# Moving the bias accumulator of a gated cross-attention block from PSUM to SBUF, and giving the freed PSUM bank to the transposes

## The chip, the cores and the metric

One NeuronCore of a Trainium2 chip runs the whole kernel. The metric is the device time of one execution in microseconds (us); the kernel before takes 1290.39 us (median of 3 runs, 1290.06 to 1290.54). Everything is float32.

## What is computed

```python
x = layernorm(x)                      # 16 sequences of 128 tokens, width 128
for i in range(4):                    # four layers
    # bias of each sequence: a small network on dist, the same for all heads
    hbias   = relu(dist[..., None] @ Wth + bth)        # 32 hidden units
    qs_bias = (hbias @ Wto + bto)[..., 0]
    logits  = k . q / 8 + mask + qs_bias               # 16 heads of 64
    x = x + softmax(logits) @ v @ Wo                   # k, v from ctx
    x = x + relu(norm(x) @ Wf1 + bf1) @ Wf2 + bf2
x = x_in + tanh(g_xattn) * norm(x)
# then one stage F: 16-head self attention of width 8, plus a top-2 of 8 mixture of experts
out = x + tanh(g_ffn) * F(layernorm(x))
```

## The kernel before

A *unit* is one sequence in one layer; there are 64, in groups of 4 (`GROUP`). Each engine has its own program, written out by hand in `step(g, i)` (one step per unit), and waits on semaphores; each engine executes its own program strictly in order. A step overlaps parts of neighbouring units: keys, values and queries of the next one, scores and softmax of the current one, output projection and the small feed-forward network of the previous ones. `walk_all` runs these steps for all 16 groups and then the steps of stage F.

**The bias.** The bias of a whole group (128 partitions x 512 columns) is made during the four steps of the group ahead of it. Of the 32 hidden units 24 go this way: ScalarE computes `relu_z` (L672), VectorE adds `weight * relu_z` to the accumulator `bias_acc` in `term` (L826 to L840; the first term of a group is the `tensor_scalar` at L836, all others the `scalar_tensor_tensor` at L839). `TERM_PLAN` says how many terms stand at each of five places of a step, for steps 0 to 3 of a group: [0,2,1,1,1], [1,2,1,1,1], [1,2,1,1,1], [1,2,2,1,1]. The other 8 units are GpSimd's: `product` (L1303), `clamp` (L1312) and `add` (L1326), two of each per step. `finish_bias` (L875) adds both sums into `bias` at the end of a group's last step. The first group's terms (26 on VectorE) stand ahead of the first scores. The last group has no successor, so its steps hold no terms.

**The softmax.** TensorE writes scores into the banks L0 and L1; VectorE adds the bias and takes the row limit (L887, `score_quad`); ScalarE takes the exponential (L690); VectorE takes the reciprocal of the sums (L895, `inverse`); GpSimd multiplies (L1287, `norm`); TensorE transposes the result into bank T0 (L429, `turn`); ScalarE (L697) and VectorE (L928) copy it by turns to SBUF (`keep_turned`): quads 0 and 2 of a unit are ScalarE's, 1 and 3 VectorE's. With a single bank each `turn` waits for the copy of the quad before it.

**The norms.** VectorE takes moments (L907, L909), GpSimd the square root (L1282, `root`), VectorE the reciprocal and the normalised rows `h` (L914, L916, L922), TensorE transposes them. GpSimd also adds `xb` (L1364). In GpSimd's step the order is root of the next unit, norm of quad 3 of the previous unit, product, clamp, norm 0, add, product, norm 1, clamp, add, norm 2, root, xb.

PSUM has eight banks of 128 x 512 floats: L0, L1, T0, ACC (the accumulator), O, M0, M1, M2. In stage F, which has no bias accumulator, T0 and ACC already take the transposes by turns (L580), and at the start, T0 and O do (L400).

Of the kernel before, what the change touches and what calls it, by code (L numbers as in the profile page):

```python
# [22 lines left out]
P = 128  # L23
# [6 lines left out]
GROUP = 4  # L30
# [70 lines left out]
def wait(eng, sem, value):  # L101

    if value < 1:
        return
    eng.wait_ge(sem, value)
# [17 lines left out]
def after(g, i, per, k=0):  # L123

    return g * (GROUP * per) + (i * per + k + 1)


def block_program(nc, x, ctx_in, dist, mask, g_xattn, g_ffn, Wq, Wk, Wv, Wo, Wth, bth, Wto, bto,
                  Wf1, bf1, Wf2, bf2, W_qkv, b_qkv, W_gate, b_gate, W_experts, b_experts, out):
    with ExitStack() as stack:  # L130
        def sb(name, shape, dt=F32):
            return stack.enter_context(nc.sbuf_tensor(name, shape, dt))

        def sem(name):
            return stack.enter_context(nc.semaphore(name))


        ident = sb("ident", [P, P])
# [4 lines left out]
        ctxT_all = sb("ctxT_all", [P, BATCHES, P])  # L143
# [17 lines left out]
        clamp_in = sb("clamp_in", [P, 2, GROUP * P])  # L161
        clamped = sb("clamped", [P, 2, GROUP * P])
        pool_acc = sb("pool_acc", [P, GROUP, P])
        bias = sb("bias", [P, GROUP, P])
        h = sb("h", [P, 2, P])
        hT = sb("hT", [P, 2, P])
# [11 lines left out]
        c_raw = score[:, :, :, :].rearrange("p q m t -> p (q m) t")  # L178
        nmax = sb("nmax", [P, QUADS, 4])
        prob = sb("prob", [P, QUADS, 4, P])  # L180
        rsum = sb("rsum", [P, QUADS, 4])
        rinv = sb("rinv", [P, QUADS, 4])
        probT = sb("probT", [P, QUADS, 4 * P])
# [41 lines left out]
        def bank(name):  # L225
            return stack.enter_context(nc.psum_tensor(name, [P, 512], F32))

        L = [bank("L0"), bank("L1")]
        T, bias_acc = [bank("T0")], bank("ACC")
        O = bank("O")  # L230
        M0, M1, M2 = bank("M0"), bank("M1"), bank("M2")

# [4 lines left out]
        cT_done, cT_kept = sem("cT_done"), sem("cT_kept")  # L237
# [12 lines left out]
        pT_even, pT_odd = sem("pT_even"), sem("pT_odd")  # L250
# [8 lines left out]
        fqk, fmax, fexp, fT, fT_kept, fpv, fsums, fatt = [sem("f_" + n) for n in ("qk", "max", "exp", "T", "T_kept", "pv", "sums", "att")]  # L259
# [131 lines left out]
        def _(pe):  # L391
# [4 lines left out]
            for n in range(BATCHES // 4):  # L396

                wait(pe, cT_kept, n - 1)
                for m in range(4):
                    last = nc.tensor.transpose((O if n % 2 else T[0])[:, m * P:(m + 1) * P], c_raw[:, 4 * n + m, :], ident[:, :])  # L400
                last.then_inc(cT_done, 1)
            pe.wait_ge(cT_kept, 4)

# [17 lines left out]
            def turn(g, i, c):  # L421

                pe.wait_ge(normed, after(g, i, 4, c))
                if c % 2:
                    wait(pe, pT_even, after(g, i, 2, c // 2))
                else:
                    wait(pe, pT_odd, after(g, i, 2, c // 2 - 1))
                for m in range(4):
                    last = nc.tensor.transpose(T[0][:, m * P:(m + 1) * P], prob[:, c, m, :], ident[:, :])  # L429
                last.then_inc(pT_done, 1)  # L430

            def apply(g, i, octet):
# [49 lines left out]
            def step(g, i):  # L482
                nxt, cur, prev, old = there(g, i + 1), there(g, i), there(g, i - 1), there(g, i - 2)

                if prev:
                    turn(g, i - 1, 2)
# [31 lines left out]
                if prev:  # L518
                    turn(g, i - 1, 3)
# [18 lines left out]
                if cur:  # L538
                    turn(g, i, 0)
                    scores(g, i, 1)  # L540
# [35 lines left out]
            def f_turn(g, i, c):  # L576
                pe.wait_ge(fexp, after(g, i, 4, c))
                wait(pe, fT_kept, after(g, i, 4, c - 2))
                for j in range(ROW_HEADS):
                    last = nc.tensor.transpose((bias_acc if c % 2 else T[0])[:, j * P:(j + 1) * P], prob[:, c, j, :], ident[:, :])  # L580
                last.then_inc(fT, 1)

            def f_apply(g, i):
# [10 lines left out]
            def f_step(g, i):  # L594
# [14 lines left out]
                if prev:  # L609
                    f_turn(g, i - 1, 2)  # L610
                    f_turn(g, i - 1, 3)
# [26 lines left out]
                if cur:  # L638
                    f_turn(g, i, 0)

                    if nxt:
                        pe.wait_ge(fq_kept, after(g, i + 1, 1))
                        pe.wait_ge(fv_kept, after(g, i + 1, 1))
                    else:
                        pe.wait_ge(fmoe, after(g, i - 1, 2, 1))
                    for a, bank_ in enumerate((M0, M1)):
                        mm(bank_[:, :], hFT[:, i % 2, :], we[:, 4 * a:4 * a + 4, :], start=True, stop=True).then_inc(fex, 1)  # L647
                    pe.wait_ge(fcT_kept, after(g, i, 1))
                    mm(M2[:, 0:P], combT[:, i % 2, :], be[:, :], start=True, stop=True).then_inc(fbe, 1)
                    f_turn(g, i, 1)  # L650
# [9 lines left out]
        def _(act):  # L660
            copy = ACT.Copy
# [43 lines left out]
                relu(0, k)  # L705
            for n in range(BATCHES // 4):
                act.wait_ge(cT_done, n + 1)
                nc.scalar.activation(ctxT_all[:, 4 * n:4 * n + 4, :], (O if n % 2 else T[0])[:, :], copy).then_inc(cT_kept, 1)  # L708
            for k in range(Z_SLOTS, Z_BEFORE):
                relu(0, k)  # L710

# [52 lines left out]
            def f_keep(g, i, c):  # L764
                act.wait_ge(fT, after(g, i, 4, c))
                wait(act, fpv, after(g, i - 1, 1))
                nc.scalar.activation(probT[:, c, :], (bias_acc if c % 2 else T[0])[:, :], copy).then_inc(fT_kept, 1)

            def f_step(g, i):
                nxt, cur, prev = f_there(g, i + 1), f_there(g, i), f_there(g, i - 1)  # L770
# [5 lines left out]
                if prev:  # L776
                    f_keep(g, i - 1, 2)
                    f_keep(g, i - 1, 3)
# [25 lines left out]
                if cur:  # L804
                    f_exps(g, i, 3)
                    f_keep(g, i, 0)
                    f_keep(g, i, 1)
# [5 lines left out]
        def _(dve):  # L813
            vec = nc.vector
# [110 lines left out]
            def keep_turned(g, i, c):  # L925
                dve.wait_ge(pT_done, after(g, i, 4, c))
                wait(dve, pv_done, after(g, i - 1, 2, c // 2))
                vec.tensor_copy(probT[:, c, :], T[0][:, :]).then_inc(pT_odd, 1)  # L928

            for k in range(STATS_TERMS[0], STATS_TERMS[1]):  # L930
                term(0, k)
# [8 lines left out]
            def step(g, i):  # L940
# [25 lines left out]
                if prev:  # L966
                    keep_turned(g, i - 1, 3)
# [36 lines left out]
                if cur:  # L1004
                    inverse(g, i, 2)
                    keep_turned(g, i, 1)
# [432 lines left out]
```

## Time and profile before

| | |
|---|---|
| profiled execution | 1290.54 us, of which the span from the first to the last instruction is 1288.4 us |
| other runs | 1290.39 us and 1290.06 us |
| TensorE | 1221.7 us busy (95% of the span) |
| VectorE | 1136.7 us (88%) |
| ScalarE | 1060.2 us (82%) |
| GpSimd | 740.4 us (57%) |
| mean granted TensorE clock | 0.984 of full speed |

The span has a start (to about 57 us), the four layers (to about 1100 us; the last bias is finished at 1026.8 us) and stage F. Busy shares are of the whole span; how an engine stands in a stretch is read from the stretch. VectorE's program has four groups of four steps per layer, and one step of the layers takes about 16.2 us. GpSimd's record of an instruction is rough. Names: PE is TensorE's matmul, PEld its weight load, DVE VectorE, ACT ScalarE, POOL GpSimd.

### The profile page before, as it was taken

The page shows a single profiled execution, that of the slowest core. Times are in us where ns is not written, and L with a number is a line of the kernel's source. Part 1 is how long each engine was busy: PE and PEld are TensorE (multiplying, and loading weights), DVE is VectorE, ACT ScalarE, POOL GpSimd, SP SyncE. Part 2 cuts the span into 40 slices and gives each one's busy share as a digit, 9 for nine tenths or more (in the row PEclk, how much of TensorE's full clock was granted, in tenths as well). Part 3 has the DMA queues.
Part 4 walks back from the last instruction along what each step waited for, and adds up shares of the span by engine and source line. Part 5 has one row for each costly group of instructions (what it writes and reads, how often), then busy time and mean ns, then how long its engine had stood idle before and what let it go on. Part 6 is the DMA issues. An engine that isn't in the chain of part 4 may idle for free.

```text
span 1288.4 us, 36240 instructions
## 1 busy us (share of the span) xinstructions
PE 1221.7 (95%) x11184; PEld 1017.2 (79%) x11184; DVE 1136.7 (88%) x4922; ACT 1060.2 (82%) x3353; POOL 740.4 (57%) x889
## 2 busy tenths in 40 slices
PE   1699999999999999999999999999999998899998
PEld 1488888888888888888888888888888887777775
DVE  4889999999999999999999999999999986588886
ACT  4698888888888888888888888888888866488886
POOL 3666666666666666666666666666666633011110
PEclk9799999999999999999999999999999999699999
DMA  7300000010100000011000000000000000000000
GB/s 219 110 2 2 2 3 2 2 33 19 36 2 2 2 3 2 18 35 36 2 2 3 2 2 2 2 2 2 2 2 2 2 2 2 1 8 8 8 8 10
DMA packets 21487, 19.32 MB, mean 15 GB/s; under 512 B 5928, under 2 KB 18096, under 8 KB 21168
## 3 DMA queue, kind: packets, MB, share of 16 engines
q1 hardware_dynamic: 21296, 17.00, 4.5%
q8 instruction: 92, 1.51, 0.5%
q14 instruction: 99, 0.81, 0.2%
HBM read 15.95 MB, written 1.05 MB: 13 GB/s over the span
## 4 chain that ended last, share of the span: by engine, by line
PE 30%; DVE 25%; ACT 22%; issue 21%; SPq 1%; DMA 1%; POOL 0%; ACTq 0%; DVEq 0%; POOLq 0%
ACT prob L690 14%; PE M L470 6%; DVE ACC L839 6%; PE O L443 5%; PE L L573 5%; DVE score L887 4%; DVE hid L963 3%; ACT relu_z L672 3%; DVE qT L1013 3%; PE M L647 2%; DVE st L907 2%; PE M L451 2%; ACT probT L697 2%; ACT oT L702 2%; DVE rs L916 2%
## 5 line engine op out<-in xcount | busy, mean ns | idle before, releaser
L690 ACT ACTIVATE prob<-score,nmax 128x128 f32<-128x128 f32 x1024 | 396.7, 392 | 100.5 <-DVE nmax L887 99.9
L1287 POOL TENSOR_TENSOR prob<-prob,rinv 128x512 f32<-128x512 f32 x256 | 266.7, 1042 | 214.7 <-DVE rinv L895 213.8
L672 ACT ACTIVATE relu_z<-dist_all,cst_all 128x512 f32<-128x512 f32 x386 | 296.0, 807 | 10.1 <-DMA dist_all<-in_fside_BxSxS 10.1
L839 DVE SCALAR_TENSOR_TENSOR ACC<-relu_z,cst_all,ACC 128x512 f32<-128x512 f32 x370 | 276.7, 748 | 8.8 <-ACT relu_z L672 5.1
L887 DVE CUSTOM_DVE_ANT_0 score<-L,bias 128x128 f32<-128x128 f32 x1024 | 234.3, 284 | 2.5 <-PE L L416 2.2
L690 ACT ACTIVATION_READ_ACCUMULATOR prob<-score,nmax 128x1 f32 x1024 | 195.3, 191 | 0.0
L429 PE MATMUL T<-ident,prob 128*128 128x128 f32 x1024 | 157.4, 276 | 1.7 <-POOL prob L1287 1.3
L443 PEld LDWEIGHTS O<-probT,v 128*64 128x64 f32 x2048 | 109.3, 136 | 59.1 <-issue 51.6
L470 PE MATMUL M<-wv_all,ctxT_all 128*128 128x512 f32 x256 | 145.3, 651 | 7.0 <-DVE hid L963 4.7
L1282 POOL TENSOR_TENSOR sd<-mv,half 128x1 f32<-128x1 f32 x128 | 70.5, 551 | 140.0 <-DVE mv L909 139.8
L416 PE MATMUL L<-kT,qT 64*128 64x128 f32 x2048 | 148.9, 285 | 0.0
L552 PEld LDWEIGHTS M<-wo_all,oT 128*128 128x128 f32 x1024 | 124.1, 192 | 30.5 <-issue 28.9
L443 PE MATMUL O<-probT,v 128*64 128x128 f32 x2048 | 140.1, 279 | 3.8 <-issue 2.5
L1326 POOL TENSOR_TENSOR pool_acc<-pool_acc,clamped 128x512 f32<-128x512 f32 x110 | 140.3, 1275 | 5.4
L416 PEld LDWEIGHTS L<-kT,qT 64*128 64x128 f32 x2048 | 124.4, 187 | 21.4 <-issue 21.2
L451 PE MATMUL M<-ctxT_all,wk_all 128*128 128x128 f32 x1024 | 137.9, 279 | 0.7 <-ACT ctxT_all L708 0.7
L451 PE MATMUL M<-hT,wq_all 128*128 128x128 f32 x1024 | 126.7, 277 | 4.4 <-DVE v L996 4.4
L429 PEld LDWEIGHTS T<-ident,prob 128*128 128x128 f32 x1024 | 116.1, 141 | 15.2 <-issue 11.2
L451 PEld LDWEIGHTS M<-ctxT_all,wk_all 128*128 128x128 f32 x1024 | 127.1, 195 | 1.1 <-ACT ctxT_all L708 1.1
L451 PEld LDWEIGHTS M<-hT,wq_all 128*128 128x128 f32 x1024 | 121.0, 194 | 5.8 <-issue 5.8
L552 PE MATMUL M<-wo_all,oT 128*128 128x128 f32 x1024 | 124.9, 275 | 0.5 <-DVE x_all L986 0.5
L1303 POOL TENSOR_SCALAR clamp_in<-dist_all,cst_all 128x512 f32<-128x512 f32 x126 | 97.8, 776 | 9.2 <-DVE cst_all L825 9.2
(140 smaller groups left out, 2214.2 us busy)
## 6 DMA issues: line engine op xcount, KB each, us to landing
wk_all<-in_L_xattn_Wk SPq DMA_DIRECT2D x4, 512.0 KB, 4.5
wv_all<-in_L_xattn_Wv SPq DMA_DIRECT2D x4, 512.0 KB, 5.0
wq_all<-in_L_xattn_Wq SPq DMA_DIRECT2D x4, 512.0 KB, 5.4
wo_all<-in_L_xattn_Wo SPq DMA_DIRECT2D x4, 512.0 KB, 6.4
wf_all<-in_L_xattn_Wf SPq DMA_DIRECT2D x8, 256.0 KB, 4.8
mask_all<-in_mask_Bx1x1xS_ff SPq DMA_DIRECT2D x1, 1024.0 KB, 13.5
out<-outF SPq DMA_DIRECT2D x16, 64.0 KB, 1.5
dist_all<-in_fside_BxSxS SPq DMA_DIRECT2D x1, 768.0 KB, 7.4
```

The lines of the kernel that those rows point to most:

```text
L416: last = mm(L[r][:, m * P:(m + 1) * P], qT[64 * r:64 * r + 64, s, j, :], kT[64 * r:64 * r + 64, s, j, :], start=True, stop=True)
L429: last = nc.tensor.transpose(T[0][:, m * P:(m + 1) * P], prob[:, c, m, :], ident[:, :])
L443: last = mm(O[64 * r:64 * r + 64, m * P:(m + 1) * P], v[:, i % 2, n * HD:(n + 1) * HD], probT[:, 2 * octet + r, m * P:(m + 1) * P], start= ...
L451: last = mm(dst[:, m * P:(m + 1) * P], w[:, j * P:(j + 1) * P], src, start=True, stop=True)
L470: mm((M0 if a else M1)[:, :], ctxT_all[:, batch_of(g, i), :], wv_all[:, layer_of(g, i) % 2, a * 512:(a + 1) * 512], start=True, stop=True) ...
L552: last = mm(M2[:, 0:P], oT[:, (i - 1) % 2, j, :], wo_all[:, ws, j, :], start=j == 0, stop=j == PAIRS - 1)
L672: nc.scalar.activation(relu_z[:, z_slot(g, k), :], dist_all[:, b:b + GROUP, :], ACT.Relu, bias=cst_all[:, l, C_BTH + k:C_BTH + k + 1], sca ...
L690: last = nc.scalar.activation(prob[:, c, m, :], score[:, c, m, :], ACT.Exp, bias=nmax[:, c, m:m + 1], scale=-1.0, accum_out=rsum[:, c, m:m ...
L839: vec.scalar_tensor_tensor(out=bias_acc[:, :], in0=relu_z[:, z_slot(g, k), :], scalar=w, in1=bias_acc[:, :], op0=ALU.mult, op1=ALU.add).th ...
L887: last = vec.tensor_tensor_reduce(out=score[:, c, m, :], in0=L[c % 2][:, m * P:(m + 1) * P], in1=bias[:, i % GROUP, :], scale=-1.0, scalar ...
L1287: gp.tensor_tensor(prob[:, c, :, :], prob[:, c, :, :], rinv[:, c, :].rearrange("p (m o) -> p m o", o=1).broadcast_to([P, 4, P]), ALU.mult) ...
L1326: gp.tensor_tensor(pool_acc[:, :, :], so_far, clamped[:, k % 2, :].rearrange("p (b t) -> p b t", b=GROUP), ALU.add).then_inc(pool_sum, 1)
```

## The change

`bias_acc` becomes an SBUF tensor of the same shape. Its PSUM bank becomes T1. Transposes go by turns to T0 (even quads, copied by ScalarE) and T1 (odd quads, copied by VectorE), in the layers, at the start and in stage F. A `turn` of the layers now waits for the copy of the quad two before it, in place of the one before. The terms, their order and the operands' sizes stay as they are.

```diff
+        bias_acc = sb("bias_acc", [P, GROUP * P])
...
-        T, bias_acc = [bank("T0")], bank("ACC")
+        T = [bank("T0"), bank("T1")]
...
-                    last = nc.tensor.transpose((O if n % 2 else T[0])[:, m * P:(m + 1) * P], c_raw[:, 4 * n + m, :], ident[:, :])
+                    last = nc.tensor.transpose(T[n % 2][:, m * P:(m + 1) * P], c_raw[:, 4 * n + m, :], ident[:, :])
...
                 pe.wait_ge(normed, after(g, i, 4, c))
-                if c % 2:
-                    wait(pe, pT_even, after(g, i, 2, c // 2))
-                else:
-                    wait(pe, pT_odd, after(g, i, 2, c // 2 - 1))
+                wait(pe, pT_odd if c % 2 else pT_even, after(g, i, 2, c // 2 - 1))
                 for m in range(4):
-                    last = nc.tensor.transpose(T[0][:, m * P:(m + 1) * P], prob[:, c, m, :], ident[:, :])
+                    last = nc.tensor.transpose(T[c % 2][:, m * P:(m + 1) * P], prob[:, c, m, :], ident[:, :])
...
-                    last = nc.tensor.transpose((bias_acc if c % 2 else T[0])[:, j * P:(j + 1) * P], prob[:, c, j, :], ident[:, :])
+                    last = nc.tensor.transpose(T[c % 2][:, j * P:(j + 1) * P], prob[:, c, j, :], ident[:, :])
...
-                nc.scalar.activation(ctxT_all[:, 4 * n:4 * n + 4, :], (O if n % 2 else T[0])[:, :], copy).then_inc(cT_kept, 1)
+                nc.scalar.activation(ctxT_all[:, 4 * n:4 * n + 4, :], T[n % 2][:, :], copy).then_inc(cT_kept, 1)
...
-                nc.scalar.activation(probT[:, c, :], (bias_acc if c % 2 else T[0])[:, :], copy).then_inc(fT_kept, 1)
+                nc.scalar.activation(probT[:, c, :], T[c % 2][:, :], copy).then_inc(fT_kept, 1)
...
-                vec.tensor_copy(probT[:, c, :], T[0][:, :]).then_inc(pT_odd, 1)
+                vec.tensor_copy(probT[:, c, :], T[1][:, :]).then_inc(pT_odd, 1)
```

## Rows read from the trace of the kernel before

**Rows 1.** By stretch: PE, PEld, DVE, ACT, POOL busy us (instructions), clock, DMA.

```profile
12.00:57.00 45.00, 19.95 (x88) 15.56 (x88) 34.84 (x105) 26.08 (x45) 22.50 (x23) 0.77 0.73 219
57.00:1027.00 970.00, 956.94 (x8913) 806.81 (x8914) 899.28 (x3883) 848.88 (x2691) 666.53 (x775) 1.00 0.03 7
...
587.21:603.35 16.14, 16.09 (x153) 13.59 (x152) 14.88 (x66) 14.18 (x46) 11.16 (x13) 1.00 0.15 39
```

**Rows 2.** Transposes L429: what TensorE idled for beside issue (us in total, times).

```profile
  POOL prob L1287: 5.3, 7
  ACT probT L697: 0.3, 1
```

**Rows 3.** Groups of instructions: busy us, mean ns of one, idle before.

```profile
L839 DVE SCALAR_TENSOR_TENSOR ACC<-relu_z,cst_all,ACC 128x512 f32<-128x512 f32 x370 | 276.7, 748 | 8.8 <-ACT relu_z L672 5.1 <-issue 0.3
...
L1153 DVE SCALAR_TENSOR_TENSOR accF<-M,comb,accF 128x128 f32<-128x128 f32 x96 | 28.7, 341 | 0.0
...
L836 DVE TENSOR_SCALAR ACC<-relu_z,cst_all 128x512 f32<-128x512 f32 x16 | 12.9, 806 | 0.9 <-ACT relu_z L672 0.9
...
L1185 DVE SCALAR_TENSOR_TENSOR outF<-bothF,tg,x 128x128 f32<-128x128 f32 x16 | 5.5, 343 | 0.0
```

**Rows 4.** One line, two SBUF inputs: ns min/median/max.

```profile
L1061 DVE TENSOR_TENSOR x<-delta,x_raw x16: 281/281/1010, 1051.8 to 1254.9; 128x128 f32<-128x128 f32 x16
```

**Rows 5.** Timeline around that line's longest, both engines (start us, us).

```profile
1051.75 1.01 DVE L1061 TENSOR_TENSOR x<-delta,x_raw 128x128 f32<-128x128 f32 x1
...
1051.56 1.05 POOL L1287 TENSOR_TENSOR prob<-prob,rinv 128x512 f32<-128x512 f32 x1 [2.73 <-DVE rinv L895]
```

**Rows 6.** The normalised rows, and GpSimd's product where one starts inside them.

```profile
L922 DVE TENSOR_SCALAR h<-x_all,mv,rs x128: 345/348/732, 34.6 to 1099.7; 128x128 f32<-128x128 f32 x128
...
409.55 0.35 DVE L922 TENSOR_SCALAR h<-x_all,mv,rs 128x128 f32<-128x128 f32 x1 [0.27 <-DVE rs L916]
409.70 0.84 POOL L1303 TENSOR_SCALAR clamp_in<-dist_all,cst_all 128x512 f32<-128x512 f32 x1
```

**Rows 7.** Timeline of one ordinary step: VectorE.

```profile
593.14 1.54 DVE L839 SCALAR_TENSOR_TENSOR ACC<-relu_z,cst_all,ACC 128x512 f32<-128x512 f32 x2
...
595.37 0.18 DVE L895 RECIPROCAL rinv<-rsum 128x4 f32<-128x4 f32 x1 [0.50 <-ACT prob L690]
595.46 0.74 DVE L839 SCALAR_TENSOR_TENSOR ACC<-relu_z,cst_all,ACC 128x512 f32<-128x512 f32 x1
...
596.96 0.08 DVE L887 DVE_READ_ACCUMULATOR2_ANT nmax<- 128x1 f32 x1
...
603.43 0.75 DVE L839 SCALAR_TENSOR_TENSOR ACC<-relu_z,cst_all,ACC 128x512 f32<-128x512 f32 x1
...
604.68 0.48 DVE L922 TENSOR_SCALAR h<-x_all,mv,rs 128x128 f32<-128x128 f32 x1
```

**Rows 8.** Timeline of the same step: GpSimd.

```profile
592.86 1.27 POOL L1326 TENSOR_TENSOR pool_acc<-pool_acc,clamped 128x512 f32<-128x512 f32 x1
594.12 0.77 POOL L1303 TENSOR_SCALAR clamp_in<-dist_all,cst_all 128x512 f32<-128x512 f32 x1
595.63 1.04 POOL L1287 TENSOR_TENSOR prob<-prob,rinv 128x512 f32<-128x512 f32 x1 [0.75 <-DVE rinv L895]
...
603.52 0.55 POOL L1282 TENSOR_TENSOR sd<-mv,half 128x1 f32<-128x1 f32 x1 [1.99 <-DVE mv L909]
604.03 1.04 POOL L1287 TENSOR_TENSOR prob<-prob,rinv 128x512 f32<-128x512 f32 x1
```

**Rows 9.** Timeline: ScalarE after quad 2 and after quad 0; TensorE's transpose of quad 3.

```profile
597.60 0.40 ACT L690 ACTIVATE prob<-score,nmax 128x128 f32<-128x128 f32 x1
...
606.03 0.40 ACT L690 ACTIVATE prob<-score,nmax 128x128 f32<-128x128 f32 x1 [1.41 <-DVE nmax L887]
...
605.43 0.60 PE L429 MATMUL T<-ident,prob 128*128 128x128 f32 x4
```

**Rows 10.** Timeline of the start: seven terms one after another.

```profile
38.16 5.58 DVE L839 SCALAR_TENSOR_TENSOR ACC<-relu_z,cst_all,ACC 128x512 f32<-128x512 f32 x7
```

## The prediction

> **What bounds the kernel now.** I read the busy times by stretch first. In the fifteen groups of steps that make a bias, TensorE is busy 957 of 970 us, VectorE 899, ScalarE 849 and GpSimd 667 at full clock; in one step of 16.14 us that is 16.09, 14.88, 14.18 and 11.16 [rows 1]. So TensorE has no slack, VectorE 16.14 - 14.88 = 1.26 us a step, GpSimd 5. What TensorE idles for ahead of its transposes shows whether the single bank T0 is a bottleneck: in 256 turns it waited once for ScalarE's copy, 0.3 us, and 5.3 us for GpSimd's product [rows 2]. Then come the groups of instructions, for the price of a term and of its likes [rows 3]. Last I looked for what happens when VectorE reads two SBUF tensors while GpSimd works, as that is what the change makes of the 370 terms [rows 4, 5].
>
> **Part 1: two banks for the transposes.** The wait for the copy just before becomes a wait for the one before that. It takes away at most the 0.3 us [rows 2]. The work that hides it is scores, values and the output projection, which stand between two turns in TensorE's queue. At the start and in stage F two banks were already used by turns. Nothing is added. I count 0, bounds 0 and -0.3 us.
>
> **Part 2: a term alone.** The accumulator as second input and as output moves from PSUM to SBUF. The same form over 128 columns takes 341 ns with an input in PSUM (L1153) and 343 ns with all in SBUF (L1185) [rows 3]: no difference. Per column it is (748 - 341) / 384 = 1.06 ns [rows 3], so a term streams for 512 x 1.06 = 0.54 us and has 0.2 us of fixed cost. I take 748 ns as before. The output in PSUM has no other row; the first term of a group (L836, 806 ns, 16 of them) then reads and writes SBUF alone and may get up to 0.27 us (half its streaming) faster, at most 15 x 0.27 = 4 us in all, bound only; I take 0.
> The Trainium skill (VectorE: DVE Perf Modes, the section on fixed extra latency of SBUF sources) gives VectorE a fixed cost of 58 cycles from SBUF against 120 from PSUM, an estimate of 65 ns per term, 24 us of VectorE's time over 370. By the two rows just compared it is nothing here.
>
> **Part 3: a term beside GpSimd.** L1061 adds two SBUF tensors. It takes 281 ns, but 1010 at the longest [rows 4]. That one started at 1051.75, when GpSimd's product (1051.56 to 1052.61) was running, and ended at 1052.76 [rows 5]: 0.15 us after it, which is its 128 columns of streaming. It stood still until GpSimd had finished. The normalised rows (L922) do the same: 345 ns alone, up to 732 [rows 6], and 0.48 where a GpSimd product ends at 605.07 [rows 7, 8]. The other way round the trace shows little: a `product` that started inside an L922 took 0.84 us [rows 6] against 0.77 [rows 8], about the 0.07 us for which such a one holds it. Before the change no term is touched: L839 has one input in PSUM, and lasts 748 ns on the mean [rows 3]. I take it that both directions hold: term and GpSimd instruction exclude each other, 0.54 us for the term, its whole record for GpSimd. Bounds: only VectorE waits, or both do.
> The Trainium skill (SBUF — State Buffer, "Who interferes with whom") says this as a rule: a VectorE instruction with two SBUF inputs and a GpSimd one that reads SBUF share a read port, and the one that comes second blocks fully. The trace agrees for the first direction (1010 against 281 ns) and weakly for the second.
>
> Now one ordinary step [rows 7 to 9], six terms, in order:
> - The pair at 593.14. GpSimd's `add` (592.86) ends at 594.13, so the first term ends at 594.13 + 0.55 = 594.68 where it ended at 593.89: +0.8. Meanwhile `product` has queued (594.12), gets its turn, 0.77 us to about 595.45, and the second term ends at 596.0 where the pair ended at 594.68: +1.3. The reciprocal at 595.37 had idled 0.5 for ScalarE, so it is 0.8 late.
> - The third term then starts first and makes `norm` of quad 1 wait. That norm ends some 1.4 late, about 598.0, and its transpose is at 598.4: hidden. Quad 2's score ends 0.8 late; ScalarE took it up 0.56 after it was ready (597.04 to 597.60), so +0.24 on the path.
> - The fourth meets the tail of a norm, +0.07. The fifth finds GpSimd idle: 0.
> - The sixth (603.43 to 604.18) starts just ahead of `root` (603.52) and holds it to 604.17, +0.65; norm 3 behind it moves from 604.03 to 604.7 and ends at 605.75, and L922, which waits for the root and then for that norm, ends 0.65 late. Behind it stands quad 0's score, for which ScalarE already idles 1.41: all of it is on the path. The transpose of quad 3 (605.43) waits for the norm too, about 0.6, beside it and not on top.
> Sum: 0.24 + 0.07 + 0.65 = 0.96, say 0.95 us a step. It can't be absorbed by TensorE, which has 0.05 us of idle time in that step.
> Fifteen groups have four such steps: 60 x 0.95 = 57 us. The last step of each group has a seventh term right behind the third; norm 1, waiting, goes between them, 1.04 + 0.55 against 0.75, +0.85, of which nothing is left to absorb: 15 x 0.85 = 13 us. The first step of a group has no sixth term, but `finish_bias`, which now also reads two SBUF tensors, stands in its place just ahead of the root and holds it by about 0.5 in place of 0.65: 15 x -0.15 = -2 us. The start: VectorE is busy 35 and GpSimd 22.5 of 45 us [rows 1], and seven terms in a row (38.16 to 43.74) [rows 10] lie in a stretch where GpSimd never pauses; taking turns, each costs 0.55 + 0.95 (the mean of 0.77, 0.77 and 1.27) instead of 0.75 to 0.8, +5 us, partly hidden by the 2.5 us that VectorE waits later. I take 4. Sum: 57 + 13 - 2 + 4 = 72 us.
> The profiled execution took 1290.54 us (span 1288.4 and 2.1 around it), 0.15 above the median of the runs. 1290.5 + 72 = 1362 us. Stage F has no term: 0.
>
> **The rivals.** What tells change from no change here is about 0.2%, 2.6 us.
> - *Absorbed, or no conflict* (5%). The three-operand form at L839 might not behave as the two-operand one at L1061, or the instructions slide apart by themselves until terms and GpSimd don't meet; then 1288 to 1292 us. For it: GpSimd has 5 us of room in a step. Against: GpSimd's 11.2 and the terms' 6 x 0.54 = 3.2 need 14.4 of 16.1 us in a fixed order.
> - *Half of it* (17%). Only VectorE waits and GpSimd never does, or the norms slide: the pair's 0.24 and the fourth's 0.07 alone, up to 0.5 a step, 60 x 0.3 to 0.5, plus 5 to 15 for the seventh terms and the start: 1313 to 1335.
> - *More of it* (19%). The shifts don't stay apart: each late norm lets the next term meet a full GpSimd instruction, VectorE loses some 4 x 0.8 us per step, of which 1.26 are slack, 1.9 on the path: 60 x 1.9 + 15 (seventh terms, start) = 129: 1420, and from 1395 to 1440.
> - *Faster* (4%). If the terms got cheaper from SBUF and the free bank let TensorE run ahead, the most there is to win is TensorE's idle time in the fifteen groups, 970 - 957 = 13 us: 1277. It decides where the waits of all terms of a step stay inside VectorE's 1.26 us of idle time and no norm is late; the pair alone, with 1.3, speaks against it.
> - The forecast (55%): 1337 to 1393.
>
> **The numbers.** 1362 us. 8 in 10 between 1315 and 1425, which leaves out the absorbed and faster cases and the ends of the other two. Faster 4%, same 3%, slower 93%.
>
> **What would show it.** The terms' mean at L839 rises from 748 ns to about 1.1 us, with a minimum near 745; single ones end 0.55 us behind a GpSimd instruction. L1287 begins later after the reciprocal. The step grows from 16.1 to about 17.1 us, in the steps with terms alone; the last group and stage F keep their lengths. TensorE idles for `prob` L1287 and VectorE's results. The wait for ScalarE's copy goes from 0.3 us to none. The prediction is wrong if L839 keeps 748 ns, or if it doubles and the step doesn't grow.

## The result: 4% slower, and the profile after

The changed kernel takes 1346.32 us (median of 4 runs, 1343.78 to 1353.19) against 1290.22 us for the kernel before: 56 us more, a ratio of 1.043 (95% interval 1.040 to 1.045). The forecast was 1362 us, between 1315 and 1425.

By stretch (PE, PEld, DVE, ACT, POOL busy us, then clock, DMA share, GB/s), to be held against [rows 1]. The second stretch starts some 5 us behind the addition that finishes the first bias and ends with the one that finishes the last:

```profile
12.00:62.00 50.00, 20.05 (x88) 15.21 (x88) 40.21 (x109) 26.37 (x45) 27.50 (x24) 0.74 0.65 198
62.00:1083.00 1021.00, 974.87 (x8909) 809.29 (x8910) 982.28 (x3878) 849.19 (x2690) 771.03 (x774) 1.00 0.02 7
...
640.00:657.00 17.00, 16.48 (x154) 13.75 (x153) 16.44 (x68) 14.89 (x46) 12.97 (x14) 1.00 0.01 2
```

The fifteen groups take 1021 us in place of 970 with the same work. VectorE's busy time rises by 83 us and GpSimd's by 104, ScalarE's by none: the two engines show as busy while they stand. TensorE, which had 13 us of idle time there, has 46; the other 18 us show as busy time of the same matmuls (974.87 against 956.94), so its busy share hides a part of its waiting. The clock is 1.00 in both.

The groups of instructions (busy us, mean ns of one, idle before) show which lines got longer, against [rows 3] and the durations in [rows 8]:

```profile
L837 DVE SCALAR_TENSOR_TENSOR bias_acc<-relu_z,cst_all,bias_acc 128x512 f32<-128x512 f32 x370 | 352.1, 952 | 8.8 <-ACT relu_z L670 5.3 <-issue 0.3
L1285 POOL TENSOR_TENSOR prob<-prob,rinv 128x512 f32<-128x512 f32 x256 | 292.0, 1141 | 185.3 <-DVE rinv L893 184.7
L1280 POOL TENSOR_TENSOR sd<-mv,half 128x1 f32<-128x1 f32 x128 | 125.3, 979 | 116.0 <-DVE mv L907 115.9
L1301 POOL TENSOR_SCALAR clamp_in<-dist_all,cst_all 128x512 f32<-128x512 f32 x126 | 120.1, 954 | 9.2 <-DVE cst_all L823 9.2
```

And the spread of single lines (ns min/median/max), with what TensorE now idles for before a transpose, against [rows 2]:

```profile
L837 DVE SCALAR_TENSOR_TENSOR bias_acc<-relu_z,cst_all,bias_acc x370: 712/752/1640, 14.0 to 1082.1; 128x512 f32<-128x512 f32 x185
...
L834 DVE TENSOR_SCALAR bias_acc<-relu_z,cst_all x16: 548/1272/1304, 13.2 to 1021.0; 128x512 f32<-128x512 f32 x16
...
L1280 POOL TENSOR_TENSOR sd<-mv,half x128: 548/996/1078, 33.0 to 1155.2; 128x1 f32<-128x1 f32 x128
...
  POOL prob L1285: 22.0, 64
```

A term alone takes what it took (median 752 ns, minimum 712), so it isn't dearer in itself; the mean of 952 comes from those that waited. The first term of a group (L834) took 548 ns where it didn't wait, but 1272 at the median; with its output in PSUM (L836) it had taken 803 to 814 ns in all 16 cases. One of them, and GpSimd's `add` beside it:

```profile
541.60 1.28 DVE L834 TENSOR_SCALAR bias_acc<-relu_z,cst_all 128x512 f32<-128x512 f32 x1
...
541.31 1.28 POOL L1324 TENSOR_TENSOR pool_acc<-mask_all,clamped 128x512 f32<-128x512 f32 x1
```

It ends 0.29 us behind `add` (542.88 and 542.59), and in each of the fifteen groups it ends 0.28 to 0.30 us behind. So this term is held too, with a single 512-column input from SBUF (its other two are columns of constants). GpSimd's root, 0.55 us before [rows 8], takes 996 ns at the median. The wait for ScalarE's copy is gone, and was 0.3 us.

Now one ordinary step, VectorE, then GpSimd, then ScalarE (start us, us):

```profile
643.52 2.71 DVE L837 SCALAR_TENSOR_TENSOR bias_acc<-relu_z,cst_all,bias_acc 128x512 f32<-128x512 f32 x2
...
646.35 0.16 DVE L893 RECIPROCAL rinv<-rsum 128x4 f32<-128x4 f32 x1
646.43 0.72 DVE L837 SCALAR_TENSOR_TENSOR bias_acc<-relu_z,cst_all,bias_acc 128x512 f32<-128x512 f32 x1
...
654.02 0.75 DVE L837 SCALAR_TENSOR_TENSOR bias_acc<-relu_z,cst_all,bias_acc 128x512 f32<-128x512 f32 x1
...
655.60 0.66 DVE L920 TENSOR_SCALAR h<-x_all,mv,rs 128x128 f32<-128x128 f32 x1
```

```profile
643.23 1.27 POOL L1324 TENSOR_TENSOR pool_acc<-pool_acc,clamped 128x512 f32<-128x512 f32 x1
644.49 1.20 POOL L1301 TENSOR_SCALAR clamp_in<-dist_all,cst_all 128x512 f32<-128x512 f32 x1
646.60 1.45 POOL L1285 TENSOR_TENSOR prob<-prob,rinv 128x512 f32<-128x512 f32 x1 [0.91 <-DVE rinv L893]
...
654.10 1.08 POOL L1280 TENSOR_TENSOR sd<-mv,half 128x1 f32<-128x1 f32 x1 [1.57 <-DVE mv L907]
655.15 1.03 POOL L1285 TENSOR_TENSOR prob<-prob,rinv 128x512 f32<-128x512 f32 x1
```

```profile
648.03 0.40 ACT L688 ACTIVATE prob<-score,nmax 128x128 f32<-128x128 f32 x1
...
657.14 0.40 ACT L688 ACTIVATE prob<-score,nmax 128x128 f32<-128x128 f32 x1 [1.45 <-DVE nmax L885]
```

The pair takes 2.71 us in place of 1.54 [rows 7]. Its first term started 0.29 after `add` did and had to wait for that one's end (644.50); then `product` had its turn, itself 1.20 in place of 0.77 [rows 8], as the first term held it; then came the second, which ended at 646.23, 0.54 after `product` (645.69). The third term keeps its 0.72 us and it is `norm` that stands, 1.45 in place of 1.04. The sixth term (654.02) is untouched too, and the root beside it takes 1.08 in place of 0.55. A standing instruction shows as a long one on either engine.

Three more rows are needed below, the seven terms at the start, and an addition that finishes a bias with the root beside it:

```profile
38.70 8.87 DVE L837 SCALAR_TENSOR_TENSOR bias_acc<-relu_z,cst_all,bias_acc 128x512 f32<-128x512 f32 x7
```

```profile
672.14 0.69 DVE L873 TENSOR_TENSOR bias<-bias_acc,pool_acc 128x512 f32<-128x512 f32 x1
...
672.29 0.94 POOL L1280 TENSOR_TENSOR sd<-mv,half 128x1 f32<-128x1 f32 x1 [1.57 <-DVE mv L907]
```

Where the 56 us lie follows from the additions that finish a bias (the first at 57.1, the last at 1083.2 us; before 52.5 and 1026.8): start +4.6, fifteen groups +51.8, all behind it -1.0. For the steps I took the time from one first residual of a unit (L1002, after the change L1000) to the next, averaged over groups 2 to 14. The table also holds the experiments, which follow; "1 to 2" goes from the residual in a group's step 1 to that in step 2.

```
us                     1 to 2   2 to 3   3 to 0   0 to 1
before                 16.22    16.78    15.99    16.18
after                  16.92    18.31    16.35    16.93
acc_only               16.91    18.31    16.34    16.93
in_all                 16.91    18.31    16.00    17.06
in_q0                  16.74    17.25    15.99    16.67
in_q1                  16.27    17.01    15.99    16.54
in_q2                  16.21    17.44    15.98    16.17
in_q34                 16.22    16.79    16.00    16.19
short_before           16.21    16.77    15.99    16.18
short_after            16.75    17.92    16.21    16.69
replan_before          17.00    16.93    17.12    16.95
replan_after           17.17    17.14    17.28    17.20
even_before            18.03    16.58    16.32    19.20
```

### The profile page after: what moved, and what is told of

It reads as the page before. It is cut to its first block, busy times and chain, and to the rows that moved or that the text cites. A ratio compares the mean times of both kernels' runs of the same rounds, so it can differ in the third digit from the quotient of the medians.

```text
span 1343.9 us, 36239 instructions
## 1 busy us (share of the span) xinstructions
PE 1238.8 (92%) x11184; PEld 1018.3 (76%) x11184; DVE 1225.5 (91%) x4922; ACT 1060.9 (79%) x3353; POOL 850.2 (63%) x889
## 4 chain that ended last, share of the span: by engine, by line
DVE 27%; ACT 23%; PE 23%; issue 20%; POOL 5%; SPq 1%; DMA 1%; DVEq 0%; ACTq 0%; POOLq 0%
ACT prob L688 14%; DVE bias_acc L837 7%; ACT relu_z L670 5%; PE L L571 5%; POOL sd L1280 4%; PE M L468 4%; DVE score L885 4%; PE O L441 4%; DVE qT L1011 3%; DVE hid L961 3%; PE T L578 2%; PE M L645 2%; DVE st L905 2%; DVE rs L914 2%; ACT probT L695 2%
## 5 line engine op out<-in xcount | busy, mean ns | idle before, releaser
L1285 POOL TENSOR_TENSOR prob<-prob,rinv 128x512 f32<-128x512 f32 x256 | 292.0, 1141 | 185.3 <-DVE rinv L893 184.7
L837 DVE SCALAR_TENSOR_TENSOR bias_acc<-relu_z,cst_all,bias_acc 128x512 f32<-128x512 f32 x370 | 352.1, 952 | 8.8 <-ACT relu_z L670 5.3
L1280 POOL TENSOR_TENSOR sd<-mv,half 128x1 f32<-128x1 f32 x128 | 125.3, 979 | 116.0 <-DVE mv L907 115.9
L427 PE MATMUL T<-ident,prob 128*128 128x128 f32 x1024 | 160.9, 280 | 5.5 <-POOL prob L1285 3.2
L441 PEld LDWEIGHTS O<-probT,v 128*64 128x64 f32 x2048 | 109.7, 136 | 59.6 <-issue 51.8
L1301 POOL TENSOR_SCALAR clamp_in<-dist_all,cst_all 128x512 f32<-128x512 f32 x126 | 120.1, 954 | 9.2 <-DVE cst_all L823 9.2
```

The lines of the kernel that those rows point to most:

```text
L427: last = nc.tensor.transpose(T[c % 2][:, m * P:(m + 1) * P], prob[:, c, m, :], ident[:, :])
L441: last = mm(O[64 * r:64 * r + 64, m * P:(m + 1) * P], v[:, i % 2, n * HD:(n + 1) * HD], probT[:, 2 * octet + r, m * P:(m + 1) * P], start= ...
L837: vec.scalar_tensor_tensor(out=bias_acc[:, :], in0=relu_z[:, z_slot(g, k), :], scalar=w, in1=bias_acc[:, :], op0=ALU.mult, op1=ALU.add).th ...
L1280: gp.tensor_tensor(sd[:, a, s:s + 1], mv[:, a, s, 1:2], half[:, 0:1], ALU.pow).then_inc(sdev[a], 1)
L1285: gp.tensor_tensor(prob[:, c, :, :], prob[:, c, :, :], rinv[:, c, :].rearrange("p (m o) -> p m o", o=1).broadcast_to([P, 4, P]), ALU.mult) ...
```

## Experiments

The theory: a VectorE instruction with two SBUF inputs and a GpSimd instruction keep each other out, in both directions, and what that costs depends on the place of the term. The rivals: the second bank matters; the output to SBUF is what costs; the loss simply follows VectorE's lost time, or the share of time that GpSimd is busy.

### The accumulator in SBUF alone (acc_only)

```diff
-        T = [bank("T0"), bank("T1")]
+        T, spare = [bank("T0")], bank("T1")
...
-                wait(pe, pT_odd if c % 2 else pT_even, after(g, i, 2, c // 2 - 1))
+                if c % 2:
+                    wait(pe, pT_even, after(g, i, 2, c // 2))
+                else:
+                    wait(pe, pT_odd, after(g, i, 2, c // 2 - 1))
...
-                    last = nc.tensor.transpose(T[c % 2][:, m * P:(m + 1) * P], prob[:, c, m, :], ident[:, :])
+                    last = nc.tensor.transpose(T[0][:, m * P:(m + 1) * P], prob[:, c, m, :], ident[:, :])
```

> The changed kernel with its first half alone: the accumulator is in SBUF, the transposes of the layers keep the single bank T0 with the waits of the kernel before (stage F and the start as before, too). Theory (terms and GpSimd's instructions keep each other out of SBUF; the second bank is worth nothing): 1346 us, within 3 us of the changed kernel, terms 952 ns on the mean. Rival (the second bank gives part of the loss back, as the copy of an odd quad by VectorE is now late): 1350 to 1360, and TensorE idles for probT before its transposes.

Measured: 1346.13 us, 1.042 times the kernel before (1.038 to 1.046), terms of 951 ns on the mean, and steps equal to the changed kernel's within 0.01 us. TensorE's idle time before the transposes (us, times) is near that after the change, and the wait for the copy is back:

```profile
  POOL prob L1288: 18.6, 63
  ACT probT L698: 0.3, 1
```

The second bank is worth nothing and costs nothing. All of the loss is the accumulator's.

### Second input from SBUF, output in PSUM (in_all), and the reverse (out_sbuf)

```diff
+        other = sb("other", [P, GROUP * P])
...
-                                             in1=bias_acc[:, :], op0=ALU.mult, op1=ALU.add).then_inc(term_done, 1)
+                                             in1=(other if place in IN_SBUF else bias_acc)[:, :], op0=ALU.mult, op1=ALU.add).then_inc(term_done, 1)
```

`other` holds zeros. For in_all `IN_SBUF` is (0, 1, 2, 3, 4), the five places of a step; a group's first term (L839 there) stays as it was. out_sbuf:

```diff
-                    vec.scalar_tensor_tensor(out=bias_acc[:, :], in0=relu_z[:, z_slot(g, k), :], scalar=w,
+                    vec.scalar_tensor_tensor(out=other[:, :], in0=relu_z[:, z_slot(g, k), :], scalar=w,
```

> The kernel before, with the accumulator in PSUM as output, but the second input of each of the 345 later terms in the fifteen groups (not of the start) taken from another SBUF tensor that holds zeros; so the terms aren't summed, and the bias is the last term alone. Theory (two SBUF inputs are what collides): the terms' mean near 950 ns, 1290 + 48 = 1338 us (the changed kernel's loss of 56 without the 5 us of the start and a few of the last addition). Rival (what costs is the output in SBUF, or reading what the term before has just written): 748 ns and 1290 us.

> The kernel before, whose terms at the scalar_tensor_tensor write to another SBUF tensor in place of the accumulator in PSUM, which they still read; so the terms aren't summed, and the bias is the first term alone. One input is in SBUF, one in PSUM, the output in SBUF. Theory (only the second SBUF input collides): terms 712 to 750 ns as before, 1290 us within 2.6. Rival (writing to SBUF collides with GpSimd's writes): terms above 850 ns and over 1320 us.

Measured: in_all 1338.5 us (1.037, 1.033 to 1.041), out_sbuf 1290.41 us (0.999, 0.997 to 1.001). The terms of each, first in_all, then out_sbuf:

```profile
L842 DVE SCALAR_TENSOR_TENSOR ACC<-relu_z,cst_all,other 128x512 f32<-128x512 f32 x345 | 325.7, 944 | 2.9 <-issue 0.3
```

```profile
L840 DVE SCALAR_TENSOR_TENSOR other<-relu_z,cst_all,ACC 128x512 f32<-128x512 f32 x370 | 273.6, 739 | 8.9 <-ACT relu_z L673 5.2 <-issue 0.3
```

With one input in PSUM and the output in SBUF a term takes 739 ns and nothing is lost; with two inputs in SBUF it takes 944 with the output in PSUM and 952 with it in SBUF. For this three-operand form it is the second read that collides. The write to SBUF even takes 9 ns off such a term. For a group's first term that isn't so: it reads one tensor from SBUF before and after the change, only its output moved, and it came to be held (the rows at L834 above). No run moves that output alone, so what its wait costs isn't separated.

### One place at a time (in_q0, in_q1, in_q2, in_q34)

The same edit as in_all, with `IN_SBUF` (0,), (1,), (2,) and (3, 4). Of the 120 terms at the second place 15 are first terms of a group and stayed as they were, so in_q1 has 105 such terms, not the 120 that its expectation names.

> The kernel before, where only the term at the first place of a step (45 of them, just ahead of the root and of the norm of quad 3) takes its second input from an SBUF tensor of zeros, so part of the sum is left out. Theory (such a term isn't slowed itself, but holds the root by 0.5 us, which moves norm 3, the normalised rows, quad 0's score and ScalarE): the term stays at 750 ns, the step grows by 0.5 to 0.65 us, 45 times: 1313 to 1320 us. Rival (only a VectorE instruction that is itself held costs time): 1290 to 1293 us.

> The kernel before, where only the two terms at the second place of each step (120 of them, those that meet GpSimd's add and product) take their second input from an SBUF tensor of zeros, so part of the sum is left out. Theory, by the terms of the prediction: the pair ends 1.2 us late (1.54 us becomes 2.7), of which the waits of VectorE and ScalarE absorb all but 0.24: 60 x 0.24 = 14 us, 1300 to 1308 us. Rival (VectorE's lost time counts in full, beyond its 1.26 us of idle time nothing is absorbed, or the 1.2 us are all on the path): 1340 us or more. Rival (idle time of 1.26 us absorbs it all): 1290 to 1293 us.

> The kernel before, where only the terms at the third place of a step (75: one in three of four steps, two in a group's last) take their second input from an SBUF tensor of zeros, so part of the sum is left out. Theory: the single one holds the norm of quad 1 by 0.4 us, which is hidden; in the last step that norm goes between the two, and the second term ends 0.85 us late: 15 x 0.8 = 12 us, 1299 to 1306 us, the whole of it in the groups' last steps. Rival (each late norm costs): 60 x 0.4, 1315 us, in all steps alike.

> The kernel before, where only the terms at the fourth and fifth places of a step (120) take their second input from an SBUF tensor of zeros, so part of the sum is left out. Theory: the fourth place meets the last 0.1 us of a norm, the fifth finds GpSimd idle; 0 to 0.07 us a step, 1290 to 1294 us, with the same form of term that costs 20 us at the first place. Rival (any term with two SBUF inputs costs something by itself): 120 of 345 terms, a third of the loss, 1305 us or more.

Measured: in_q0 1310.81 us (1.014, 1.010 to 1.018), in_q1 1299.75 (1.008, 1.005 to 1.011), in_q2 1302.54 (1.009, 1.005 to 1.013), in_q34 1290.72 (1.0005, 0.998 to 1.003). in_q2 and in_q34 lie in the range expected of them; in_q0 lies 2 us below its own, and in_q1 just below, as both cost less than forecast.

in_q0, its terms as a group, and one of them beside the root:

```profile
L842 DVE SCALAR_TENSOR_TENSOR ACC<-relu_z,cst_all,other 128x512 f32<-128x512 f32 x45 | 34.1, 759 | 0.3 <-issue 0.3
...
599.92 0.76 DVE L842 SCALAR_TENSOR_TENSOR ACC<-relu_z,cst_all,other 128x512 f32<-128x512 f32 x1
...
601.50 0.67 DVE L925 TENSOR_SCALAR h<-x_all,mv,rs 128x128 f32<-128x128 f32 x1
...
600.00 1.08 POOL L1286 TENSOR_TENSOR sd<-mv,half 128x1 f32<-128x1 f32 x1 [1.98 <-DVE mv L912]
```

The term takes 759 ns, as ever. VectorE isn't held at all by it, and yet 45 such terms cost 20 us: the root is 0.53 us longer (1.08 less 0.55), and each step that has one is 0.47 to 0.52 us longer. That is the direction of which the trace before had shown only 0.07 us, and it is the largest single part of the loss (1.48 of the changed kernel's 3.34 us per group).

in_q1, the 105 terms, one pair, and the `product` that goes between:

```profile
L842 DVE SCALAR_TENSOR_TENSOR ACC<-relu_z,cst_all,ACC 128x512 f32<-128x512 f32 x265 | 196.7, 742 | 6.5 <-ACT relu_z L674 5.0 <-issue 0.3
...
L842 DVE SCALAR_TENSOR_TENSOR ACC<-relu_z,cst_all,other 128x512 f32<-128x512 f32 x105 | 131.7, 1254 | 2.1
...
600.13 2.72 DVE L842 SCALAR_TENSOR_TENSOR ACC<-relu_z,cst_all,other 128x512 f32<-128x512 f32 x2
...
601.10 1.21 POOL L1307 TENSOR_SCALAR clamp_in<-dist_all,cst_all 128x512 f32<-128x512 f32 x1
```

The other way round: these terms take 1254 ns on the mean, the pair 1.18 us too long, and the loss is 9.8 us, 0.05, 0.23, 0.00 and 0.36 us in the four steps. VectorE stands for 54 us (105 x 0.51, against the 742 ns of this kernel's other terms), and more than four fifths of that don't reach the time. 35 us are taken from VectorE's waits ahead of the reciprocal, which fall from the first row, before, to the second, in_q1 (us in total, times, longest):

```profile
DVE rinv L895 <- ACT prob L690: 51.4, 108, 0.9
DVE rinv L898 <- ACT prob L692: 16.5, 37, 0.9
```

in_q2, a single term, the pair of a group's last step, and the norm beside that:

```profile
616.18 0.75 DVE L842 SCALAR_TENSOR_TENSOR ACC<-relu_z,cst_all,other 128x512 f32<-128x512 f32 x1
632.31 2.19 DVE L842 SCALAR_TENSOR_TENSOR ACC<-relu_z,cst_all,other 128x512 f32<-128x512 f32 x2
...
632.48 1.47 POOL L1291 TENSOR_TENSOR prob<-prob,rinv 128x512 f32<-128x512 f32 x1 [0.75 <-DVE rinv L898]
```

The single one lengthens the norm of quad 1 to 1.47 us too (the one that starts at 616.35), and no step with a single one grows (table: 16.21, 15.98, 16.17). All of the loss is in "2 to 3", 0.66 us, where the norm goes between the two terms. in_q34, its other terms and the 120 with two SBUF inputs, then one of these at the fourth place and the first root of the step beside it:

```profile
L842 DVE SCALAR_TENSOR_TENSOR ACC<-relu_z,cst_all,ACC 128x512 f32<-128x512 f32 x250 | 187.5, 750 | 8.8 <-ACT relu_z L674 5.1 <-issue 0.3
...
L842 DVE SCALAR_TENSOR_TENSOR ACC<-relu_z,cst_all,other 128x512 f32<-128x512 f32 x120 | 90.6, 755 | 0.0
...
601.16 0.75 DVE L842 SCALAR_TENSOR_TENSOR ACC<-relu_z,cst_all,other 128x512 f32<-128x512 f32 x1
...
601.33 0.99 POOL L1286 TENSOR_TENSOR sd<-mv,half 128x1 f32<-128x1 f32 x1
```

Nothing lost. The fifth place meets an idle GpSimd, but the fourth does not: it holds the first root of the step by 0.44 us (0.99 against 0.55), nearly as long as the first place holds the second root, and no step grows by more than 0.01. VectorE has the copy of the queries to make before it needs the first root (the root ends at 602.32, and VectorE takes it up at 602.43), and waits for roots no more than before (1.3 us in both); in in_q0 it waits 11.7 us. So the same collision costs 0.5 us or nothing, by what stands behind the root.

By the table the places nearly add up: (1.48 + 0.64 + 0.63 + 0.03) us per group of four steps is 2.8, against 3.1 for in_all.

### A shorter GpSimd program (short_before, short_after)

In both kernels `product`, `clamp` and `add` work on one column in place of 512, with this edit and two like it (`pool_acc` is filled with zeros once, at the start):

```diff
-                gp.tensor_scalar(clamped[:, k % 2, :], clamp_in[:, k % 2, :], cst_all[:, l, C_HI + col:C_HI + col + 1],
+                gp.tensor_scalar(clamped[:, k % 2, 0:1], clamp_in[:, k % 2, 0:1], cst_all[:, l, C_HI + col:C_HI + col + 1],
```

> The kernel before, with GpSimd's product, clamp and add (252 + 126 instructions of 0.77 and 1.28 us) cut to one column each, so GpSimd's share of the bias is left out; its norms, roots and additions stay. This is the base for the next run. Both theories: 1285 to 1290 us, as GpSimd isn't what bounds the kernel.

> The changed kernel with the same cut of GpSimd's product, clamp and add. Theory (the loss is made place by place, most of it where a term holds root and norm): against the kernel before with the same cut the pair's 12 to 14 us go away and some of the start's, and 35 to 45 us of the 56 stay. Rival (the loss follows how much of the time GpSimd is busy: 771 us less 380 is half): 25 to 28 us stay.

Measured: 1289.42 us (0.9995, 0.998 to 1.001) and 1321.69 us (1.025, 1.021 to 1.029), so 32 us are left, between what the two theories gave. The medians don't decide; the stretches do. From the first to the last addition that finishes a bias short_after takes 1012.3 us against 975.1 in short_before, 37 us more, where the changed kernel lost 52 (by the table 2.4 us per group in place of 3.3). The start is equal within 0.1 us. Behind the last addition short_after took 6 us less (255.5 against 261.7), at a mean granted clock of 0.99 in the last 185 us against 0.96 in the last 192. acc_only, whose GpSimd program is whole, took 255.5 us there too, also at 0.99, and the changed kernel 260.7 at 0.95; so these 6 us aren't the cut's. In short_after the terms hardly wait (first row), the root stands as long as ever (second):

```profile
L837 DVE SCALAR_TENSOR_TENSOR bias_acc<-relu_z,cst_all,bias_acc 128x512 f32<-128x512 f32 x370 | 286.6, 775 | 8.8 <-ACT relu_z L670 5.3 <-issue 0.3
...
L1283 POOL TENSOR_TENSOR sd<-mv,half 128x1 f32<-128x1 f32 x128 | 125.0, 977 | 122.9 <-DVE mv L909 122.7
```

VectorE's lost time fell from 204 ns per term to 27, by seven eighths, and seven tenths of the loss in the groups stayed. There the theory's 35 to 45 us holds (37) and the rival's 25 to 28 doesn't; over the whole execution 32 is below the theory's range.

### Other plans of terms (replan_after, replan_before, even_before)

```diff
-TERM_PLAN = plan([[0, 2, 1, 1, 1], [1, 2, 1, 1, 1], [1, 2, 1, 1, 1], [1, 2, 2, 1, 1]])
+TERM_PLAN = plan([[0, 2, 1, 1, 2], [0, 2, 1, 1, 2], [0, 2, 1, 1, 2], [0, 2, 1, 1, 2]])
```

even_before has [[0, 2, 1, 1, 2], [1, 2, 1, 1, 1], [1, 2, 1, 1, 1], [1, 2, 1, 1, 1]].

> The changed kernel with another plan of terms: the one at the first place of a step goes to the fifth place, where GpSimd is idle, and each step has six (0, 2, 1, 1, 2), so no step has two terms around the norm of quad 1. All 24 are there. Theory (the loss is made at places): of the 56 us the first place's 24 and the seventh term's 10 go away; the pair, the last addition and the start stay: 1290 + 10 + 5 + 5 = 1310, within 1303 to 1316 us; the root's mean falls from 979 ns to below 750. Rival (as many terms, as busy a GpSimd, as much loss): 1340 us or more.

> The kernel before (accumulator in PSUM) with the same plan (0, 2, 1, 1, 2 in every step), as the base for the run beside it, and as a try at a faster kernel, since of the four steps of a group the one with the seventh term is the longest (16.74 us from residual to residual against 16.15). Without collisions the place of a term should hardly matter: 1290 us by that; if the seventh term is what makes the long step, up to 15 x 0.6 = 9 us less, 1281 us.

> The kernel before with the smaller edit: only the seventh term of a group's last step is moved to the fifth place of the first step, so that each step has six terms. If the seventh term makes the long step: 1281 to 1286 us. Rival (TensorE's own work in that step makes it long, as it is 99% busy in all of them): 1290 us within 2.6.

Measured: replan_after 1351.82 us (1.048, 1.044 to 1.051), replan_before 1328.18 (1.028, 1.025 to 1.031), even_before 1365.49 (1.057, 1.054 to 1.060). The ranges failed but for one, that of replan_after's rival (1340 or more), which is met only because the base moved too: the place of a term matters by itself, with the accumulator in PSUM, by up to 75 us. In replan_before VectorE waits for the root (18.1 us; 1.3 before), which is less than half of the 38 us lost; for the rest no cause is shown. And even_before waits for ScalarE's `relu_z` (83.3 us in the row; 5.1 before, [rows 3]). First replan_before (us in total, times, longest), then even_before:

```profile
DVE sde L914 <- POOL sd L1282: 18.1, 46, 0.7
```

```profile
L839 DVE SCALAR_TENSOR_TENSOR ACC<-relu_z,cst_all,ACC 128x512 f32<-128x512 f32 x370 | 277.0, 749 | 86.7 <-ACT relu_z L672 83.3
```

A term at the first place filled VectorE's time while GpSimd took the root; at the fifth it stands ahead of the moments that the root needs, and VectorE then waits. In even_before terms come before ScalarE has made their input. So a term at the first place is cheap with the accumulator in PSUM and dearest with it in SBUF. Between the two kernels of the same plan the accumulator costs 23.6 us by the medians. In their traces it is 5.1 us in the start and 12.6 from the first to the last addition that finishes a bias, against the 5 and 15 that the theory left there, and far from the rival's 50. These numbers fit, on a base that wasn't foreseen. The sign that the theory named did not come: the root's mean is 808 ns, not below 750, which fits the terms at the fourth place still holding the first root, as in in_q34. No plan tried beats the kernel before.

## Why the prediction was right, and where its terms were off

- **What bounds the kernel**: as put. TensorE, with 0.05 us of idle time in an ordinary step, has 0.52 after.
- **Two banks: 0 to -0.3 us.** As put (acc_only).
- **A term alone: as before.** 712 to 752 ns, and 739 in out_sbuf. The first term of a group, for which I gave a bound only, takes 548 ns at least against 806 [rows 3], 0.26 less, as bounded. But mostly it waits, 1272 at the median, which I hadn't counted, though L922 [rows 6], with one tensor input too, had already shown it. What this costs isn't measured alone; the step in which it stands grew by 0.36 us in all. The estimate of 65 ns less by the Trainium skill (VectorE: DVE Perf Modes, fixed extra latency of SBUF sources) isn't seen: in_q34 gives 755 ns with the second input from SBUF, 750 with it from PSUM.
- **A term beside GpSimd, both directions.** Shown: each engine's instruction waits for the other's, and for the three-operand term the output in SBUF doesn't count (out_sbuf). The Trainium skill (SBUF — State Buffer, "Who interferes with whom") had both halves of this, the trace before firmly one.
- **The pair, 1.3 us late and 0.24 on the path.** 1.17 late. in_q1 gives 0.05, 0.23, 0.00 and 0.36, 0.16 on the mean: most is absorbed by waits, as described, but not step by step. One 0.24 for all steps came near by luck.
- **The third term makes norm 1 late, hidden.** Right (in_q2).
- **The fourth term, 0.07.** 0.00 to 0.01 (in_q34). I had it meet only the tail of a norm; it also holds the first root by 0.44 us, which I hadn't seen, and which costs nothing.
- **The sixth term, 0.65.** This term of the sum was too large: the root was held for 0.53 us and the step grew by 0.47 to 0.52 (in_q0). I had let the term keep the root out until its own end, 0.2 us of fixed cost and 0.54 of streaming; the root was free 0.12 us before that. Together with the pair an ordinary step grew by 0.70 to 0.75 us, not 0.95: over 45 steps 10 us too much.
- **The seventh term, 0.85, 13 us.** 1.53 us in that step against 0.70 in an ordinary one, 0.83; the third-place pair by itself gives 0.66 of it (in_q2).
- **The last addition in place of the sixth term, 0.8 us in that step.** The largest miss for a single step: 0.36. It holds the root for 0.39 (L1280 beside it takes 0.94 us), and the pair, which I had counted there like elsewhere, adds nothing to that. (in_q1 has 0.00 there, but its first term isn't held, so it doesn't test the whole pair.) 15 x 0.45 = 7 us too much.
- **The start, 4 us.** 4.6: seven terms in a row took 8.87 us in place of 5.58 [rows 10], less than my 10.5.
- **The sum.** 72 us forecast, 56 measured; 10 and 7 us of the difference are the two terms above.
- **The signs.** I named 1.1 us as the mean of a term; it is 0.95, as only the terms at the second place, the pair around norm 1 and those at the start are held for long. The step was named as about 17.1 us; ordinary ones take 16.92 to 16.93. The norm was to begin later after the reciprocal; it begins 0.09 us behind it (0.08 before), and shows as longer instead (1.45 against 1.04).
- **The rivals.** "Only VectorE waits" is excluded by in_q0, "the shifts add up" by the places' sum. "Faster" never had room: the two things that it needed are each zero.

Still open: why the pair costs 0.36 us between steps 0 and 1 and 0.05 between 1 and 2, with the same 2.7 us; what the wait of a group's first term costs by itself; and whether a plan made for the SBUF accumulator, rather than moved by hand, would come near 1290 us.

## What to carry to other kernels

Before moving an operand from PSUM to SBUF, count the SBUF inputs of its VectorE instruction: the three-operand term with two of them excluded GpSimd, in both directions, and one left in PSUM avoided it at no cost. Look at one-input instructions too: the `tensor_scalar` that starts the sum was held once its output was in SBUF as well. Price such a collision by what is queued behind the instruction that is held, not by the time that it stands: here 1.2 us of VectorE's waiting cost 0.2, 0.5 us of one root cost 0.5, and 0.44 us of the other nothing. A trace shows the exclusion even where it is rare, in the longest instruction of a line (1010 against 281 ns): look at the maxima, and at what the other engine did just then.

## What the runs showed of the hardware that wasn't expected

- A three-operand VectorE instruction of 128x512 that isn't held itself can hold a 128x1 instruction of GpSimd for 0.53 us, about its streaming time by the estimate of 0.54: 0.55 became 1.08.
- They take turns by instruction. Of two terms in a row the second didn't follow the first; a GpSimd instruction that had queued meanwhile went between them, whole, in each such case shown (2.71, 2.72 and 2.19 us for a pair of 1.54).
- For the three-operand term output to SBUF in place of PSUM took 9 ns off 748 (out_sbuf), and collided with nothing.
- A `tensor_scalar` of 128x512 with one tensor input took 803 to 814 ns from SBUF to PSUM. From SBUF to SBUF it took 548 ns alone, and beside GpSimd's `add` it ended 0.29 us behind it, about half the streaming time of a three-operand term.
